# Cross-attention on one core: the weights' mean on another engine, a reordered prologue, tail and factors' chain

## The edit

- The mean of the weights: ScalarE also copies the column sums scaled by a 0/1 column (`picks`), GpSimd adds them over the partitions into every partition (`partition_all_reduce`), and `centre` reads the result in SBUF. The two TensorE products `weight_mean` are gone.
- The start: 7 warm-up products instead of 9; the slices of x are loaded ahead of those of Wq; VectorE makes the high half of x for the first group, ScalarE that of Wq; the first products take x's low half before Wq's. The orders of ScalarE and VectorE in the prologue are changed too.
- In steps 4 and later `norm_guess` stands directly ahead of `norm_finish`, after the splits of the attention.
- The tail: a key projection changes places with `probability_sums`; `near_sums` comes behind the first value projection; the sums of the last batch are split off `last_values` and run one group ahead of it; one copy of values moves ahead of the attention's splits; `most_out` goes through the output pieces for one group of heads at a time.

```diff
-WARM_UP = 9
+WARM_UP = 7
...
-        pick_mean = maxima_flat[:, 2 * D:2 * D + P]
+
+        picks = maxima_flat[:, 2 * D:2 * D + 1]
...
+        prob_sums_flat = prob_sums[:].rearrange("p g n -> p (g n)")
+        picked_part = prob_sums_flat[:, 0:D]
+        w_mean = [prob_sums_flat[:, (i + 1) * D:(i + 2) * D] for i in range(2)]
...
+                sp.dma_start(xT_raw[0][:, k], xT[k * P:(k + 1) * P, 0:QCOLS]).then_inc(xT_first[k], 16)
                 sp.dma_start(wq_raw[:, k], wqT[k * P:(k + 1) * P]).then_inc(wq_in[k], 16)
-                sp.dma_start(xT_raw[0][:, k], xT[k * P:(k + 1) * P, 0:QCOLS]).then_inc(xT_first[k], 16)
...
-            def weight_mean(i):
-                pe.wait_ge(part_kept, i + 1)
-                if i == 0:
-                    pe.wait_ge(picks_ready, 1)
-                nc.tensor.matmul(mean_bank[i], pick_mean, w_part[:, i], start=True, stop=True
-                                 ).then_inc(mean_in_psum, 1)
...
-                pe.wait_ge(xT_hi, k + 1)
+                pe.wait_ge(x0_hi, k + 1)
+                pe.wait_ge(wq_hi, k + 1)
                 for g in range(G):
                     nc.tensor.matmul(dst[g], wh[g], nTh[:, k], start=k == 0, stop=False)
+                pe.wait_ge(xT_lo, k + 1)
+                for g in range(G):
+                    nc.tensor.matmul(dst[g], wh[g], nTl[:, k], start=False, stop=False)
                 pe.wait_ge(wq_lo, k + 1)
                 for g in range(G):
-                    nc.tensor.matmul(dst[g], wl[g], nTh[:, k], start=False, stop=False)
-                pe.wait_ge(xT_lo, k + 1)
-                for g in range(G):
-                    last = nc.tensor.matmul(dst[g], wh[g], nTl[:, k], start=False, stop=k == DC - 1)
+                    last = nc.tensor.matmul(dst[g], wl[g], nTh[:, k], start=False, stop=k == DC - 1)
...
-                    elif i == 1 and k == 3:
-                        weight_mean(0)
                     elif i == 2 and k == 1:
                         weight_sums(1)
-                    elif i == QN - 1 and k == 1:
-                        weight_mean(1)
 
             def k_projection(b, g):
                 if b == 0:
 
                     if g == 0:
                         pe.wait_ge(w_lo, DC)
-                    elif g == G - 1:
-                        pe.wait_ge(centred, 2 * DC)
+                    elif g == 2:
+                        pe.wait_ge(part_picked, 2)
...
-            def last_values(g):
-
+            def last_sums(g):
                 pe.wait_ge(probs_ready, G * LAST + g + 1)
                 if g == 0:
 
                     pe.wait_ge(attn_scaled, LAST)
+                elif g == 1:
+
+                    pe.wait_ge(v_kept, SC * LAST + 1)
                 for c in range(SC):
                     for j in range(HG):
                         at = slice(HEAD_DIM * j, HEAD_DIM * (j + 1))
                         nc.tensor.matmul(last_banks[g][at, T:2 * T], ones[0:rows[c], 0:HEAD_DIM],
                                          probs[0:rows[c], g, c, j * T:(j + 1) * T],
                                          start=c == 0, stop=c == SC - 1)
+
+            def last_values(g):
                 if g == 0:
 
                     pe.wait_ge(v_kept, SC * B)
...
-            def most_out(m):
-
-                if m == 0:
+            def most_out(g):
+
+                if g == 0:
                     pe.wait_ge(attn_lo, G * QN)
                     pe.wait_ge(s_kept, SC * G * B)
-                for g in range(G - 1):
-                    if m == 0:
-                        pe.wait_ge(last_lo, g + 1)
+                pe.wait_ge(last_lo, g + 1)
+                for m in range(DC):
                     split_product(piece_banks[m][:, 0:QCOLS], woh[:, g, out_columns(m)], wol[:, g, out_columns(m)],
                                   attnTh[:, g], attnTl[:, g], g == 0, False)
...
             scores(b, 1)
+            k_projection(LAST, 0)
             probability_sums(b - 1)
-            k_projection(LAST, 0)
             scores(b, 2)
             k_projection(LAST, 1)
             scores(b, 3)
...
             scores(LAST, 3)
             for g in range(G):
                 values(b, g)
+            v_projection(LAST, 0)
             near_sums()
-            v_projection(LAST, 0)
             v_projection(LAST, 1)
             v_projection(LAST, 2)
+
+            last_sums(0)
             for g in range(G):
+                if g < G - 1:
+                    last_sums(g + 1)
                 last_values(g)
-            for m in range(DC):
-                most_out(m)
+            for g in range(G - 1):
+                most_out(g)
             for m in range(DC):
...
+            def split_wq(k):
+                act.wait_ge(wq_in[k], 16)
+                nc.scalar.copy(wqh[:, k], wq_raw[:, k]).then_inc(wq_hi, 1)
+
             def split_xT(i, k):
-                if i == 0:
-                    act.wait_ge(wq_in[k], 16)
-                    nc.scalar.copy(wqh[:, k], wq_raw[:, k]).then_inc(wq_hi, 1)
-                    act.wait_ge(xT_first[k], 16)
-                elif k == 0:
+                if k == 0:
                     act.wait_ge(xT_in[i % 2], 16 * ((i + 1) // 2))
-                if i >= 1:
-                    act.wait_ge(xT_used, DC * (i - 1) + k + 1)
+                act.wait_ge(xT_used, DC * (i - 1) + k + 1)
                 nc.scalar.copy(nTh[:, k], xT_raw[i % 2][:, k]).then_inc(xT_hi, 1)
 
             def keep_q(i, g):
...
             def keep_part(i):
                 act.wait_ge(part_in_psum, i + 1)
                 nc.scalar.copy(w_part[:, i], part_bank[i]).then_inc(part_kept, 1)
+                if i == 0:
+                    act.wait_ge(picks_ready, 1)
+                else:
+                    act.wait_ge(w_mean_ready, i)
+                nc.scalar.activation(picked_part, part_bank[i], ACT.Identity, scale=picks).then_inc(part_picked, 1)
...
             for k in range(DC):
-                split_xT(0, k)
+                split_wq(k)
             for i in range(1, QN):
-                split_xT(i, 0)
+                if i != 2:
+                    split_xT(i, 0)
                 if i == QN - 1:
-                    split_centred_hi(0, 0)
-                    split_centred_hi(0, 1)
-                split_xT(i, 1)
+                    split_centred_hi(0, 2)
+                if i != 2:
+                    split_xT(i, 1)
                 if i == QN - 1:
                     keep_part(1)
-                    split_centred_hi(0, 2)
+                split_xT(i, 2)
+                if i == QN - 1:
                     split_centred_hi(0, 3)
-                split_xT(i, 2)
                 for g in range(G - 1):
                     keep_q(i - 1, g)
                 split_xT(i, DC - 1)
...
                 if i == 1:
                     act.wait_ge(gate_in, 16)
                     nc.scalar.activation(gate_sb[:, 1:2], gate_sb[:, 0:1], ACT.Tanh).then_inc(gate_ready, 1)
+                    split_xT(2, 0)
+                    split_xT(2, 1)
                     keep_part(0)
+                elif i == 2:
+                    split_centred_hi(0, 0)
+                    split_centred_hi(0, 1)
...
             keep_v(LAST, 0)
+            keep_v(LAST, 1)
             for g in range(G):
                 split_attn_hi(QN - 1, g)
-            keep_v(LAST, 1)
             keep_v(LAST, 2)
...
+            for i in range(2):
+
+                pool.wait_ge(part_picked, i + 1)
+                pool.sem_inc(waited_pool, 1)
+                nc.gpsimd.partition_all_reduce(w_mean[i], picked_part, P, bass.bass_isa.ReduceOp.add
+                                               ).then_inc(w_mean_ready, 1)
+                pool.wait_ge(w_mean_ready, i + 1)
...
+            def split_first(k):
+
+                dve.wait_ge(xT_first[k], 16)
+                nc.vector.tensor_copy(nTh[:, k], xT_raw[0][:, k]).then_inc(x0_hi, 1)
+                dve.wait_ge(x0_hi, k + 1)
+                nc.vector.tensor_tensor(nTl[:, k], xT_raw[0][:, k], nTh[:, k], ALU.subtract).then_inc(xT_lo, 1)
+                dve.wait_ge(wq_hi, k + 1)
+                nc.vector.tensor_tensor(wql[:, k], wq_raw[:, k], wqh[:, k], ALU.subtract).then_inc(wq_lo, 1)
...
             def centre(i, k):
 
                 if k == 0:
-                    dve.wait_ge(mean_in_psum, i + 1)
+                    dve.wait_ge(w_mean_ready, i + 1)
                 if DC * i + k >= 2:
                     dve.wait_ge(w_lo, DC * i + k - 1)
                 nc.vector.scalar_tensor_tensor(w_centred[:, k % 2], (wk_raw, wv_raw)[i][:, k],
-                                               gamma_sb[:, k:k + 1], mean_bank[i], ALU.mult, ALU.subtract
+                                               gamma_sb[:, k:k + 1], w_mean[i], ALU.mult, ALU.subtract
...
             split_xT_lo(2, 1)
+
             layer_norm_stats(0)
             split_xT_lo(2, 2)
-            split_xT_lo(2, 3)
             centre(0, 0)
             centre(0, 1)
+            split_xT_lo(2, 3)
```

(26 more changed lines are left out.)

## The computation

```python
a = _layer_norm(audio_kv, ln_gamma, ln_beta)
Q = (hidden_states @ Wq.T).reshape(B, Tt, HEADS, HEAD_DIM).transpose(0, 2, 1, 3)
K = (a @ Wk.T).reshape(B, Ta, HEADS, HEAD_DIM).transpose(0, 2, 1, 3)
V = (a @ Wv.T).reshape(B, Ta, HEADS, HEAD_DIM).transpose(0, 2, 1, 3)
scores = jnp.einsum('bhtd,bhsd->bhts', Q, K) * scale
scores = jnp.where(mask, scores, jnp.float32(-jnp.inf))
attn = jax.nn.softmax(scores, axis=-1)
out = jnp.einsum('bhts,bhsd->bhtd', attn, V)
out = out.transpose(0, 2, 1, 3).reshape(B, Tt, D)
out = out @ Wo.T
return hidden_states + jnp.tanh(gate) * out
```

## Where the time went without the edit

| what | before |
|---|---|
| time, median of 3 runs | 464.73 us (464.24 to 465.14) |
| profiled execution, its own time | 464.59 us |
| its span in the profile | 462.8 us |
| TensorE busy (PE) | 457.2 us, 99% of the span |
| VectorE busy (DVE) | 375.0 us, 81% |
| ScalarE busy (ACT) | 333.3 us, 72% |
| GpSimd busy (POOL) | 116.8 us, 25% |
| mean granted TensorE clock | 0.999 |

### Profiler output for the unedited kernel

The page is one execution under the profiler, slowest core; times in us unless marked ns, Lnnn a source line. Parts: engine busy times, 40 slices in busy tenths (PEclk is TensorE's granted clock), DMA queues, the critical chain, the costliest instruction groups (busy, mean ns, idle before and its releaser), DMA issues.

```text
span 462.8 us, 13013 instructions
## 1 busy us (share of the span) xinstructions
PE 457.2 (99%) x5487; PEld 395.3 (85%) x5487; DVE 375.0 (81%) x646; ACT 333.3 (72%) x573; POOL 116.8 (25%) x71
## 2 busy tenths in 40 slices
PE   9999999999999999999999999999999999999997
PEld 8889888888888887888988888888888888889886
DVE  6387979896989799788969787897878597889882
ACT  4563757978797988997979979747576586759650
POOL 0000014151515140232323141313223231425600
PEclk9999999999999999999999999999999999999999
DMA  8987441323232321425043121212122123101101
GB/s 243 322 250 252 129 129 49 102 68 103 67 103 85 103 85 39 151 81 183 22 139 130 58 83 52 89 52 77 62 56 69 44 67 127 53 21 42 38 3 71
DMA packets 31906, 45.12 MB, mean 97 GB/s; under 512 B 5768, under 2 KB 24024, under 8 KB 31848
## 3 DMA queue, kind: packets, MB, share of 16 engines
q1 hardware_dynamic: 31848, 44.29, 30.3%
HBM read 40.24 MB, written 4.02 MB: 96 GB/s over the span
## 4 chain that ended last, share of the span: by engine, by line
PE 86%; DVE 8%; ACT 2%; DMA 1%; SPq 1%; issue 1%; POOL 1%; DVEq 0%; POOLq 0%; ACTq 0%
PE ps_w L374 22%; PE ps_w L375 20%; PE ps_w L376 20%; PE ps_s L519 10%; PE ps_av L539 6%; PE ps_av L552 2%; DMA v_all<-in_xT 1%; DVE maxima L1151 1%; DVE probs L1160 1%; PE ps_s L374 1%; PE ps_s L375 1%; PE ps_s L376 1%; DVE maxima L1155 1%; DVE q_sb L1160 1%; DVE recip_bc L1224 1%
## 5 line engine op out<-in xcount | busy, mean ns | idle before, releaser
L973 POOL PARTITION_ALL_REDUCE maxima<-maxima x64 | 115.7, 1808 | 302.0 <-DVE maxima L1155 302.0
L765 ACT ACTIVATE probs<-ps_s,key_all 128x400 f32<-128x400 f32 x180 | 110.2, 682 | 37.8 <-PE ps_s L519 37.6
L1160 DVE TENSOR_TENSOR probs<-probs,maxima 128x1200 f32<-128x1200 f32 x60 | 83.6, 1394 | 3.4 <-POOL maxima L973 3.4
L772 ACT ACTIVATE probs<-probs 128x1200 f32<-128x1200 f32 x60 | 72.2, 1204 | 19.2 <-DVE probs L1160 19.0
L519 PEld LDWEIGHTS ps_s<-q_sb,kT 32*128 32x128 f32 (+1 forms) x1536 | 46.2, 179 | 15.0 <-issue 14.3
L519 PE MATMUL ps_s<-q_sb,kT 32*128 32x100 f32 (+1 forms) x1536 | 56.9, 277 | 0.0
L1151 DVE TENSOR_TENSOR maxima<-probs 128x400 f32<-128x400 f32 x60 | 36.6, 610 | 19.9 <-ACT probs L765 19.4
L756 ACT ACTIVATE v_all<-ps_w,key_all 128x512 f32<-128x512 f32 (+1 forms) x47 | 32.0, 680 | 23.5 <-PE ps_w L376 23.5
L374 PE MATMUL ps_w<-wqh,wkh 128*128 128x362 f32 x128 | 43.6, 341 | 0.0
L376 PE MATMUL ps_w<-wqh,wkl 128*128 128x362 f32 x128 | 42.3, 331 | 0.0
L375 PE MATMUL ps_w<-wql,wkh 128*128 128x362 f32 x128 | 41.7, 325 | 0.0
(11 more groups left out here) (176 smaller groups left out, 945.5 us busy)
## 6 DMA issues: line engine op xcount, KB each, us to landing
cT<-in_ctxT SPq DMA_DIRECT2D x32, 361.0 KB, 3.1
ctx_sb<-in_ctx SPq DMA_DIRECT2D x16, 512.0 KB, 3.9
ctx_sb<-in_ctx SPq DMA_DIRECT2D x16, 210.0 KB, 4.4
std_bc<-std_scratch SPq DMA_DIRECT2D x16, 180.5 KB, 3.2
recip_bc<-recip_scratch SPq DMA_DIRECT2D x56, 50.0 KB, 1.9
v_all<-in_xT SPq DMA_DIRECT2D x3, 800.0 KB, 7.6
x_all<-in_xT SPq DMA_DIRECT2D x12, 200.0 KB, 3.1
out_columns_dram<-x_all SPq DMA_DIRECT2D x12, 200.0 KB, 2.3
```

Source lines behind the costliest of these rows:

```text
L765: nc.scalar.activation(probs_of(b)[:, g, c].rearrange("p (j t) -> p j t", j=HG), ps_s[:, :, c * T:(c + 1) * T], ACT.Identity, bias=key_all ...
L772: nc.scalar.activation(probs_of(b)[:, g], probs_of(b)[:, g], ACT.Exp, scale=scale).then_inc(probs_ready, 1)
L973: nc.gpsimd.partition_all_reduce(rowmax[:, g % 2], colmax[:, g % 2], P, bass.bass_isa.ReduceOp.max).then_inc(rowmax_ready, 1)
L1160: nc.vector.tensor_tensor(probs_of(b)[:, g], probs_of(b)[:, g], rowmax[:, g % 2:g % 2 + 1].to_broadcast([P, SC, GT]), ALU.subtract).then_i ...
```

## Expected

TensorE was taken as the bound, busy 457.2 of 462.8 us. Gains of 1.7 (start), 0.9 (steps) and 1.2 us (tail) sum to 3.8, less 0.3 for new waits: 3.5 us, so 461.2 us, range 459.9 to 463.0.

## Timing with the edit

New time over old: 0.993, so faster.

| what | before | after |
|---|---|---|
| median time | 464.76 us (6 runs, 464.24 to 465.14) | 461.33 us (6 runs, 460.99 to 462.14) |
| ratio after / before | | 0.993 (0.9918 to 0.9942) |
| span of the profiled execution | 462.8 us | 459.2 us |

What follows compares the result with a forecast made beforehand.

Steps and rivals of the forecast that it cites:

- terms for step 4 and for everything from batch 14 on: Steps and tail: 0.9 us for the waits of 0.4 and 0.6 us, and 1.2 us for the tail.
- The mean: Prologue: the two TensorE products of the weights' mean, 0.86 us each on the chain, go to GpSimd; gain 1.7 us.
- 0.3 us off for new waits: Reordered prologue: 0.3 us taken off the summed gain of 3.8 us for new waits there.
- The start: First queries may start a little sooner, but TensorE then waits 0.25 us for load-derived data; nothing booked.
- The rival: Start: a hole after the shorter warm-up, first queries twice as long, end near 466 us; slower overall was given 0.05.
- 0.9 us for the waits of 0.4 and 0.6 us in the steps: An output piece's wait for splits and the last steps' sums stopping TensorE both go; 0.9 us together, VectorE then the chain.
- 1.2 us in the tail: Tail: 0.5 us for sums, 0.45 us for the last projection's wait, some 0.3 us for earlier copies; booked as 1.2 us.
- a moved group of sums: Tail: 24 products, weight loads 0.50 us, leave the stretch behind the last values' wait of 0.34 us; 0.5 us booked.
- The wait of 0.45 us in the last projection: Tail, at 451.91 us: goes because the projection runs by factor group rather than output piece; 0.45 us booked.
- The 0.3 us for earlier copies: Tail: some 0.3 us booked for the earlier copies, within the 1.2 us.

## Review

### Why the prediction was right, and which terms were off

The prediction said 461.2 us, measured were 461.33 us. The sum came out nearly exact, partly by luck. Its terms for step 4 and for everything from batch 14 on come to 2.1 us against 2.24 us in the traces, but the shares are wrong: the first was read as 0.4 us and brought 0.82 us, the others were booked with 1.7 us and brought 1.42 us. And some 0.3 us outside the span, which no term of the sum has, took back what the traces gained over the forecast.

- **Main cause.** TensorE is busy 99% of the span, and the change shortens its path in three places: two full-precision products for the weights' mean (0.86 us each), the waits of step 4 (0.8 us) and the waits from batch 14 on (1.4 us). With the two products put back into the changed kernel, the profiled span grew from 459.2 to 461.0 us and the median time from 461.33 to 463.61 us. The Trainium skill, page "FP8 and Floating Point Precision", section "TensorE Precision Notes", says that full FP32 takes four passes through the array; the trace agrees in kind: such a product over 512 columns takes 0.86 us on the chain, a product of a split operand over 512 columns 0.23 us.
- **The mean, forecast 1.7 us with 0.3 us off for new waits: right in size.** With only the prologue's part of the change, the kernel took 463.56 us against 464.75 us; the stretch from the first column sums to the first scores shrank by 1.70 us, and the shift at the first scores (0.91 us in that trace) reached the first final piece as 0.92 us. In the changed kernel's own trace the first scores came 1.39 us earlier. The rest is 0.14 us of a later load and some 0.2 us ahead of the key projection, told in the last section. That GpSimd's result is needed only many microseconds later was wrong for VectorE, which reads it first: 1.1 us behind the end of the reduction in the changed kernel, and with only the prologue's part VectorE waited 0.62 us for it. TensorE waited in neither.
- **The start, booked with nothing: right in number, its reason only in part.** The reason was that the second queries wait for a load whatever the warm-up does. In the traces before and after they do (it landed at 12.96 and 13.11 us). But TensorE itself came no sooner: with the shorter warm-up it came to the product behind the first queries at 13.87 us, before at 13.61 us. In all four other kernels with the old warm-up, and in the changed kernel with the two products put back, it did not wait for that load. The rival, TensorE running on at its low level of 1.2 GHz through all of the first queries, did not come: the hole ahead of them is 0.19 us, the first four products take 0.2 us longer than before, and the rest keep the old rate. The price given for it, near 466 us, does not follow from its own terms: about 9 us of work at half the rate end about 9 us later, near 470 us.
- **0.9 us for the waits of 0.4 and 0.6 us in the steps: mis-sized, in both halves.** The forecast read the waits list, where step 4 has one wait of 0.4 us. Moving the first part of the factors' chain alone took 0.83 us out of step 4 (463.81 us against 464.75 us): from start to start the listed wait cost 0.56 us, and the same delay of VectorE also held the last values, for 0.17 us. The other half, the 0.6 us wait of batch 14, was worth nothing by itself: with only the key projection and the sums of batch 13 exchanged the kernel took 464.98 us against 464.75 us, and the time returned as a wait of 0.87 us ahead of near_sums, the sums of batch 14. That VectorE is the chain there was in the prediction, but only as a discount and not as a full stop.
- **1.2 us in the tail: mis-sized alone, near in company.** The tail's edits without that exchange shortened the stretch from batch 14's first scores by 0.54 us (464.04 us against 464.68 us). One step was wrong in kind: the forecast booked a moved group of sums with its own 0.50 us, but TensorE must execute it anyway, so that it saves at most the wait that it fills, 0.34 us. From the last sums to the last projection 0.21 us were saved. The wait of 0.45 us in the last projection brought 0.40 us. The 0.3 us for earlier copies are not there without the exchange.
- **What was missed: the two belong together.** Exchange and tail together save 1.42 us in the traces, the tail alone 0.54 us, the exchange alone nothing, and the exchange with near_sums behind the first value projection nothing either (464.96 us against 464.68 us). The exchange brings TensorE to the tail 0.8 us early, where two things stood in its way one behind the other: the bank of near_sums, which VectorE frees, and the copies of values, which queue behind splits on ScalarE. With near_sums moved behind the value projection, one copy moved ahead and a group of sums in the gap that remained, the 0.88 us came through; which of the last two edits carries how much was not separated.

Not run: the changed kernel with nine warm-up products, the tail's edits one by one, and any kernel that would show what costs the 0.3 us outside the span. That the start gains nothing is read from the traces.

### What to carry to other kernels

A wait that is taken from the busiest engine only counts if the engine that caused the next wait is also early; follow the chain past the removed wait before booking it, and expect edits in such a stretch to be worth something only together. Work moved into a wait saves the wait, never its own length. Size a wait by the starts around it, here 0.56 us, and not by its listed idle time, here 0.39 us. Where single executions scatter by half a microsecond, compare stretches between instructions that both kernels have: nine steps here repeat within 0.03 us, while start and span move with what happens in the first 15 us.

### What the runs showed of the hardware

**GpSimd's reduction over partitions.** Adding 512 columns over 128 partitions took 3.26 and 3.23 us, some four times what TensorE needed (0.86 us). TensorE's path does not see it: the first result is read at 25.71 us, 1.1 us after its reduction ends. With the prologue's part alone VectorE waited 0.62 us for it, and TensorE's stretch was shorter by 1.70 us all the same.

**GpSimd's reduction held VectorE up.** The second reduction and VectorE's instruction that began 0.05 us behind it, in the timeline of the changed kernel:

```profile
31.34 3.23 POOL L984 PARTITION_ALL_REDUCE prob_sums<-prob_sums  x1 [6.73 <-ACT prob_sums L729]
```
```profile
28.91 0.57 DVE L1078 TENSOR_TENSOR nTl<-v_all,nTh 128x400 fp32r<-128x400 f32 x1
...
31.39 2.62 DVE L1078 TENSOR_TENSOR nTl<-v_all,nTh 128x400 fp32r<-128x400 f32 x1
```

The same subtraction of two tiles takes 0.57 us elsewhere, and the reduction was no longer than the first one (3.26 us). In the execution with the prologue's part alone, statistics with one input stood there instead, and they took their usual 1.87 us during the reduction. The Trainium skill, page "SBUF — State Buffer", section "SBUF: two separate sides", states that a VectorE instruction with two SBUF inputs and a GpSimd instruction that reads SBUF lock each other out for a whole instruction. The trace agrees in kind; in length it does not, since the subtraction ended at 34.01 us, 0.56 us before the reduction did. The trace with the prologue's part alone has the same at its first reduction, which began at 22.01 us and took 3.26 us: a subtraction of the same form that began at 23.57 us took 1.11 us. Both subtractions end 2.67 us behind the start of the reduction. Less their usual 0.57 us, that is an estimate of 2.1 us of its 3.2 us in which VectorE was held. In the same trace two subtractions of two tiles that started 2.09 and 2.72 us into the second reduction (31.93 to 35.17 us) took their usual 0.70 and 0.56 us.

With the prologue's part alone the subtraction that was held in the changed kernel ran ahead of the reduction: it began at 30.98 us, 0.41 us earlier, and the reduction 0.59 us later. Whether the two meet hangs on such shifts; in the changed kernel a load of context had kept VectorE waiting 2.35 us for its first statistics. The changed kernel's VectorE reached the first context split at 42.44 us, against 40.90 us with the prologue's part alone, and the key projection began with a gap and a longer first product, about 0.2 us. That the held subtraction caused this 0.2 us is argued from the order of VectorE's list, not tested; with the two products put back VectorE reached that split at 41.28 us and the stretch had nothing over before's.

**The start scatters, and not through the load alone.** The load that gates the second queries took 6.40 us in the kernel before, 6.54 us in the changed one and 7.10 us with the prologue's part alone, from the same position in the queue. The first scores of unchanged prologues lie between 61.01 and 61.94 us, but for another reason: only in the kernel before did TensorE wait for that load. In the other four it started the second queries right behind the first, between 13.80 and 14.71 us, and the scatter arose earlier. From the first warm-up product to the end of the first four query products these four took 4.62 to 5.33 us, start to start, and the kernel before 4.44 us. The first four products alone took 0.83 to 1.48 us there; later groups of four take 0.73 us, so that TensorE began at a rate that was as low as half of the later one. What ends the slow stretch sooner or later was not tested.
